# Attention over 16 heads per batch: one loop per group of four heads against one sequence of 320 units

**Profiler page.** The page is one execution under the profiler, slowest core; times in us unless marked ns, Lnnn a source line. Parts: engine busy times, 40 slices in busy tenths (PEclk is TensorE's granted clock), DMA queues, the critical chain, the costliest instruction groups (busy, mean ns, idle before and its releaser), DMA issues.

```text
span 3316.3 us, 62704 instructions
## 1 busy us (share of the span) xinstructions
PE 2631.9 (79%) x20986; PEld 1476.3 (45%) x21024; DVE 2020.8 (61%) x2933; ACT 1153.3 (35%) x1630; POOL 1184.1 (36%) x937
## 2 busy tenths in 40 slices
PE   6487778787842999998966868778785199999898
PEld 4342455555521555543433345555553145554344
DVE  3559789898767333322635979898875933333254
ACT  1111555555603333322212045545562333333221
POOL 0032667675522000003732257677653200000265
PEclk9589889898876999987987989999888599999699
DMA  5121000000030111113442100000003011111243
GB/s 184 76 67 51 14 10 10 10 0 1 0 127 10 54 63 47 63 58 93 147 136 66 45 19 9 10 15 1 0 0 127 0 52 60 48 63 61 76 128 124
DMA packets 106282, 176.27 MB, mean 53 GB/s; under 512 B 14982, under 2 KB 61063, under 8 KB 103847
## 3 DMA queue, kind: packets, MB, share of 16 engines
q1 hardware_dynamic: 105862, 170.38, 15.6%
q10 hardware_dynamic: 288, 4.19, 0.3%
HBM read 109.39 MB, written 65.01 MB: 53 GB/s over the span
## 4 chain that ended last, share of the span: by engine, by line
PE 64%; DVE 13%; issue 13%; ACT 3%; POOL 3%; DMA 2%; DVEq 2%; SPq 0%; ACTq 0%; POOLq 0%
PE ps L1439 10%; PE ps L1462 10%; PE ps L1338 7%; PE ps L1303 6%; PE ps L1358 6%; PE ps L1540 4%; PE ps L1543 4%; PE ps L1541 3%; DVE row_max L969 3%; ACT p L700 2%; DVE row_max L1023 2%; PE ps L1520 2%; PE ps L1519 2%; PE ps L1452 2%; PE ps L1417 1%
## 5 line engine op out<-in xcount | busy, mean ns | idle before, releaser
L700 ACT ACTIVATE p<-ps 128x1024 f32<-128x1024 f32 (+2 forms) x640 | 565.9, 895 | 326.2 <-PE ps L1358 268.3
L569 POOL TENSOR_TENSOR p_lo<-p 128x1024 f16<-128x1024 f32 (+2 forms) x328 | 578.9, 1778 | 258.1 <-ACT p L700 257.2
L969 DVE TENSOR_REDUCE row_max<-ps 128x512 f32 (+1 forms) x960 | 527.9, 598 | 92.9 <-PE ps L1306 78.2
L613 POOL TENSOR_TENSOR o_th<-o_th,mu_l 128x512 f32<-128x512 f32 x128 | 194.5, 1545 | 1032.1 <-DMA o_th<-logits_scratch 1032.0
L1303 PE MATMUL ps<-k_stack,q_stack 96*128 96x512 f16 (+3 forms) x1280 | 421.7, 368 | 171.3 <-DVE row_max L969 119.3
L998 DVE TENSOR_TENSOR p_lo<-p 128x1024 f16<-128x1024 f32 (+2 forms) x312 | 438.9, 1418 | 81.7 <-ACT p L700 81.6
L1338 PE MATMUL ps<-q_stack,k_stack 97*128 x1280 | 401.9, 389 | 80.0 <-ACT p L700 40.0
L1358 PE MATMUL ps<-v_stack,p 128*128 128x65 f16 x4352 | 376.4, 200 | 16.1 <-DVE p_lo L998 9.2
L1358 PE MATMUL ps<-v_stack,p_lo 128*128 128x65 f16 x4352 | 374.3, 200 | 0.0
L1358 PEld LDWEIGHTS ps<-v_stack,p 128*128 128x128 bf16 x4352 | 332.1, 102 | 82.8 <-issue 17.6
L1358 PEld LDWEIGHTS ps<-v_stack,p_lo 128*128 128x128 f16 x4352 | 315.1, 102 | 43.8 <-issue 10.0
(11 more groups left out here) (218 smaller groups left out, 4353.3 us busy)
## 6 DMA issues: line engine op xcount, KB each, us to landing
logits_scratch<-l_st SPq DMA_DIRECT2D x64, 512.0 KB, 3.4
o_th<-logits_scratch SPq DMA_DIRECT2D x128, 256.0 KB, 3.2
q_stack<-qk_scratch SPq DMA_DIRECT2D x96, 128.0 KB, 2.7
qk_scratch<-o_tl SPq DMA_DIRECT2D x40, 256.0 KB, 2.2
x_scratch<-xf SPq DMA_DIRECT2D x32, 256.0 KB, 2.0
w_sb<-in_L_ffn_W_dram SPq DMA_DIRECT2D x32, 256.0 KB, 2.9
o_th<-in_L_ffn_W_dram SPq DMA_DIRECT2D x32, 256.0 KB
mu_h<-x_scratch SPq DMA_DIRECT2D x8, 1024.0 KB, 8.0
```

Source lines behind the costliest of these rows:

```text
L569: pool.tensor_tensor(p_lo[:, k % 4, 0:w], p32[:, k % 4, 0:w], p_hi[:, k % 4, 0:w], ALU.subtract).then_inc(lo_pool, 1)
L700: act.activation(p32[:, k % 4, 0:w], scores_of(k, w), ACT.Exp, scale=SM_SCALE).then_inc(exp_done, 1)
L969: dve.reduce_max(row_max[:, h, i, p:p + 1], ps[:, 5 + m % MAX_BANKS, 0:w], AX.X).then_inc(a_max, 1)
```

**Timings so far.**

| | us |
|---|---|
| time, median of 3 runs (3293.29 to 3301.6) | 3296.35 |
| time of the profiled execution | 3318.16 |
| its span | 3316.3 |
| PE busy in the span (20986 matmuls) | 2631.9 |
| DVE busy | 2020.8 |
| POOL busy | 1184.1 |
| ACT busy | 1153.3 |

**Reference program.**

```python
q = q * cos + rotate_half(q) * sin
k = k * cos + rotate_half(k) * sin
qg = q.reshape(b, t, HKV, G, D)                     # B, T, H, HKV, D = 2, 2048, 16, 4, 32; G = 4
attn = jnp.einsum('bikgd,bjkd->bkgij', qg, k) * scale
attn = jnp.where(causal, attn, jnp.finfo(dt).min)
p = jax.nn.softmax(attn.astype(jnp.float32), axis=-1).astype(dt)
out = jnp.einsum('bkgij,bjkd->bikgd', p, v).reshape(b, t, H * D)
return out @ Wo
```

**Change tried.** All 16 heads of a batch become one sequence of 320 units, written out without the loops over heads and groups. The scores of a head's first two units are issued while the last two units of the head before still wait for their values. The maxima are taken for the head that stands four heads later, two tiles with each unit; each head's row of maxima is made, transposed and stored by itself. Rows and transposed outputs share the ring of three PSUM banks (5, 6, 7) with the tiles of the maxima. The outputs of a group are split and transposed within steps 9 to 17 of the next group's first head, and two buffers hold them in turn. In the part ahead of the attention, the rows of heads 0 to 2 are made between the tiles, in one of the two PSUM slots there, and ScalarE writes the ones of k_stack earlier.

```diff
-WITH_STEP = [list(range(k * NA // NS, (k + 1) * NA // NS)) for k in range(NS)]
+AHEAD = G
+UT = H * NU
+NM = (H - AHEAD) * NA
+ROW_STEP = 1
+SPLIT_STEPS = [9, 10]
+TURN_STEPS = [11, 13, 15, 17]
+MAX_BANKS = (5, 6, 7)
+ROW_AT = [h * NF + 4 for h in range(1, G)]
...
+def maxima_ring():
+
+    at, items = [[] for _ in range(UT)], []
+    for u in range(UT):
+        n, k = divmod(u, NU)
+        if n + AHEAD < H:
+            at[u] += [("unit", n * NA + m) for m in range(k * NA // NU, (k + 1) * NA // NU)]
+        if k == ROW_STEP and n + AHEAD - 1 < H:
+            at[u].append(("row", n + AHEAD - 1))
+        if n and n % G == 0 and k in TURN_STEPS:
+            at[u].append(("turn", (n // G - 1) * 4 + TURN_STEPS.index(k)))
+        items += at[u]
+    bank = {item: MAX_BANKS[v % 3] for v, item in enumerate(items)}
+    held = {item: items[v - 3] if v >= 3 else None for v, item in enumerate(items)}
+    return at, bank, held
+
+
+ITEMS_AT, RING_BANK, RING_HELD = maxima_ring()
+
+
+def first_ring():
+
+    items = []
+    for u in range(G * NF):
+        if u in ROW_AT:
+            items.append(("row", ROW_AT.index(u)))
+        items.append(("unit", u))
+    slot, before = {}, {}
+    for v, item in enumerate(items):
+        slot[item], before[item] = v % 2, items[v - 2] if v >= 2 else None
+    return slot, before
+
+
+FIRST_SLOT, FIRST_BEFORE = first_ring()
...
+        o_sums = (o_sb[:, :, :], w_l[:, :, :].rearrange("p k n -> p (k n)").bitcast(F32)[:, 0:T].rearrange("p (t n) -> p t n", t=NT))
+        o_h, o_l = (w_h[:, 2 * part:2 * part + 2, :].rearrange("p k n -> p (k n)")[:, 0:T].rearrange("p (t n) -> p t n", t=NT) for part in range(2))
...
+                def maxima_stored(g, h):
+
+                    sp.wait_ge(c_act, b * H + g * G + h + 1)
+                    settle(sp)
+                    load(q_stack[SROWS:KROWS, g % 2, h, :], max_t[:, :], c_row)
...
+                def attend():
+                    for u in range(UT):
+                        for n, j in ended(u - 2 - LAG):
+                            evacuate(n, j)
+                        w = width(UNITS[u % NU][1])
+                        act.wait_ge(s_ps, b * UT + u + 1)
+
+                        act.wait_ge(pv_done, b * UT + u + 1)
+                        act.activation(p32[:, u % 4, 0:w], scores_of(u, w), ACT.Exp, scale=SM_SCALE).then_inc(exp_done, 1)
+                        for kind, i in (ITEMS_AT[u - 1] if u else []):
+                            if kind == "row":
+                                maxima_row(i, RING_BANK[kind, i])
+                            elif kind == "turn":
+                                outputs_quarter(i // 4, i % 4, RING_BANK[kind, i])
+                    evacuate(H - 1, 3)
...
+                    if n == N_FIRST - 1:
+                        act.activation(k_stack[SROWS:KROWS, :, :].rearrange("p g t -> p (g t)"),
+                                       onesf[SROWS:KROWS, 0:1].to_broadcast([1, HKV * T]), ACT.Copy)
+                    if n in (N_FIRST + 2, N_FIRST + 5, N_FIRST + 8):
+                        r = (n - N_FIRST) // 3
+                        maxima_row(r, 2 * FIRST_SLOT["row", r])
+                attend()
+                for q in range(4):
+                    outputs_quarter(HKV - 1, q, q)
...
+                def maxima_row(r):
+
+                    dve.reduce_max(max_sb[:, :], row_max[:, :, :], AX.X).then_inc(c_dve, 1)
+                    dve.wait_ge(c_dve, 2 * (b * H + r) + 1)
+                    if r:
+                        dve.wait_ge(c_ps, b * H + r)
+                    dve.tensor_scalar(neg_max[:, :], max_sb[:, :], -1.0, None, ALU.mult).then_inc(c_dve, 1)
+
...
+                def attend():
+                    for u in range(UT + 5):
+                        for n, j in ended(u - 4 - LAG):
+                            sums_inverse(n, j)
+                        if u >= UT:
+                            continue
+                        n, k = divmod(u, NU)
+                        if not ON_POOL[n // G][k]:
+
+                            w = width(UNITS[k][1])
+                            dve.wait_ge(exp_done, b * UT + u + 3)
+                            dve.tensor_tensor(p_lo[:, u % 4, 0:w], p32[:, u % 4, 0:w], p_hi[:, u % 4, 0:w],
+                                              ALU.subtract).then_inc(lo_dve, 1)
+                        for kind, i in ITEMS_AT[u]:
+                            if kind == "unit":
+                                take_maximum(i)
+                        if n and n % G == 0 and k in SPLIT_STEPS:
+                            split_outputs(n // G - 1, SPLIT_STEPS.index(k))
+                        if k == NU - 1 and n + AHEAD < H:
+                            dve.wait_ge(a_max, b * NM + (n + 1) * NA)
+                            maxima_row(n + AHEAD)
+                    sums_inverse(H - 1, 3)
...
+                def split_outputs(g, part):
                     u = b * HKV + g
+                    if part == 0:
+
+                        dve.wait_ge(o_done, (u + 1) * (4 * G) + 2)
+                        if g:
+                            dve.wait_ge(ot_ps, u * 4)
+                        dve.tensor_copy(o_h, o_sums[g % 2]).then_inc(o_split, 1)
...
-                def attend(g):
-
-                    u = b * HKV + g
-                    pe.wait_ge(c_row, (u + 1) * 16)
-
-                    pe.wait_ge(ot_done, u * 4 + 1)
-                    if g == 0:
-                        pe.wait_ge(ld_q[1], b * (6 * NCH * 16) + 3 * NCH * 16)
-                    settle(pe)
-                    with pe.Fori(0, G) as h:
-                        n = u * G + h
...
-                        scores(0)
-                        scores(1)
-                        for k in range(NS):
-                            if g + 1 < HKV:
-                                for m in WITH_STEP[k]:
-
-                                    pe.wait_ge(a_max, ((b * (HKV - 1) + g) * G + h) * NA + MAX_HELD[m] + 4)
-                                    score_rows(g + 1, h, *MAX_UNITS[m], 5 + m % MAX_BANKS).then_inc(a_ps, 1)
-                            if k + 2 < NU:
-                                scores(k + 2)
-                            if k >= LAG:
-                                values(k - LAG)
...
+                def ring_free(item):
+
+                    held = RING_HELD[item]
+                    if held and held[0] == "unit":
+                        pe.wait_ge(a_max, b * NM + held[1] + 1)
+                    elif held and held[0] == "row":
+                        pe.wait_ge(c_act, b * H + held[1] + 1)
+                    elif held:
+                        pe.wait_ge(ot_done, b * (HKV * 4) + held[1] + 2)
+
+                def scores(u):
+                    n, k = divmod(u, NU)
+                    g, h = divmod(n, G)
+                    j, tiles = UNITS[k]
+                    if k == 0:
+                        pe.wait_ge(c_row, (b * H + n + 1) * 16)
+
...
+                def attend():
+
+                    pe.wait_ge(first_max, (b + 1) * (G * NF) + 2)
+                    pe.wait_ge(pj_sb, (b + 1) * NPJ)
+                    pe.wait_ge(ld_q[1], b * (6 * NCH * 16) + 3 * NCH * 16)
+                    scores(0)
+                    scores(1)
+                    for u in range(UT + LAG):
+                        for kind, i in (ITEMS_AT[u] if u < UT else []):
+                            if kind == "unit":
+                                n = i // NA + AHEAD
+                                if i % NA == 0 and n // G >= 2:
+                                    pe.wait_ge(ld_q[n // G % 2], b * (6 * NCH * 16) + 3 * NCH * 16 + (n % G + 1) * 48)
+                                ring_free((kind, i))
+                                score_rows(n // G, n % G, *MAX_UNITS[i % NA], RING_BANK[kind, i]).then_inc(a_ps, 1)
+                        if u + 2 < UT:
+                            scores(u + 2)
+                        if u >= LAG:
+                            values(u - LAG)
+                        for kind, i in (ITEMS_AT[u] if u < UT else []):
+                            if kind == "row":
+                                ring_free((kind, i))
+                                maxima_row(i, RING_BANK[kind, i])
+                            elif kind == "turn":
+                                ring_free((kind, i))
+                                turn_quarter(i // 4, i % 4, RING_BANK[kind, i])
...
+                        if u in ROW_AT:
+                            r = ROW_AT.index(u)
+
+                            pe.wait_ge(first_max, b * (G * NF) + FIRST_BEFORE["row", r][1] + 3)
+                            maxima_row(r, 2 * FIRST_SLOT["row", r])
+                        held = FIRST_BEFORE["unit", u]
+                        if held and held[0] == "row":
+                            pe.wait_ge(c_act, b * H + held[1] + 1)
+                        else:
+                            pe.wait_ge(first_max, b * (G * NF) + (held[1] + 3 if held else 2))
```

(116 more changed lines are left out.)

146 lines of the change are left out of this document (36 added, 110 removed).

**Outcome.** New time over old: 0.9577, so faster.

| | before | after |
|---|---|---|
| time, median (lowest to highest), us | 3298.97 (3293.29 to 3303.46) | 3160.39 (3156.84 to 3162.09) |
| ratio, 95% interval | | 0.9577 (0.9558 to 0.9596) |
| span of the profiled execution, us | 3316.3 | 3160.0 |

The profiled execution of before was about 20 us slower than its median, so differences between the two traces are somewhat larger than those of the medians.

What follows compares the result with a forecast made beforehand. VectorE was taken to pace groups 0 to 2, standing still at joins. Per batch, 33 us there, 7 at the start and 5 in group 3, less 4 for rows, gave 41, 82 for both: 3214 us, range 3165 to 3262.

Steps and rivals of the forecast that it cites:

- VectorE paces groups 0 to 2: In groups 0 to 2 VectorE sets the pace: busy 130.15 of the first group's 148 us, TensorE 120.89.
- Once the gaps shrink VectorE is busy 95% of the time: Groups 0 to 2: with shrunken gaps VectorE is busy 95% of the time, giving about 142 us per group.
- VectorE's work stays, about 135.5 us per group: In groups 0 to 2 VectorE's work stays, per group: 130 us, 3.5 of splits and some 2 of rows.
- 40 to 45 us per batch in the three groups, of which 33 were counted: Groups 0 to 2 give 40 to 45 us per batch; 33 counted, as in-order waits on three banks keep some.
- The heads' joins cost VectorE's idle time: Between heads, ScalarE waits 4.75 us for final values before the next head's first exponential; VectorE then lacks new exponentials.
- The joins of groups: Between groups 0 and 1 ten microseconds pass with VectorE busy 4.45, for maxima, rows and splits.
- The start gains 7, the rows in the first part cost 4: Before the first exponential: the 7.02 us copy of ones leaves the path, gaining about 7; first-part rows cost about 4.
- Group 3 gains 5: Group 3, where no engine reaches 82%, gains about 5 us per batch from its three joins.

**Why the prediction was right in direction and fell short in size.**

Main cause of the measured outcome: in the groups with maxima VectorE sets the pace, and the change cut both its idle time and its work. In the first batch's attention the profiled time fell by 80.8 us; VectorE's idle time fell from 84.2 to 26.3 us and its busy time from 484.9 to 462.1 us. Two steps, put back into the changed kernel, undo 87 of the 139 us: with each head's first scores held back again until the last values of the head before (drained heads) it took 3210.8 instead of 3160.4 us, and with a head's 40 tiles of maxima spread as before as well, so that four stand in the two steps ahead of that join, 3247.4 us.

- *VectorE paces groups 0 to 2.* Right, and supported by a run: in the kernel before, with GpSimd's low halves cut to 16 columns, VectorE's low halves took 33.7 instead of 45.4 us in the second group, the group 137.2 instead of 153.9 us, and the kernel 3231.8 instead of 3299.5 us. VectorE's busy time fell by 12.6 of the group's 16.7 us; GpSimd's shorter operations and a granted clock of 0.96 instead of 0.89 are in the rest.
- *Once the gaps shrink VectorE is busy 95% of the time.* Right: 126.07 of 131.8 us in the second group, 96%.
- *VectorE's work stays, about 135.5 us per group.* This step failed. The work was 119.7, 126.1 and 125.8 us in the three groups. The 32 low halves of the second group fell from 45.4 to 37.1 us with the same shapes, because they ran beside GpSimd's for 8.4 us instead of 23.5: 2.24 us for one that was held up so, 1.22 us for one that wasn't. At 95% the forecast work would have taken 142 us; the group took 131.8. That the order of the work decides this was shown by moving it alone: with drained heads the low halves took 42.5 us beside GpSimd's for 15.6, and with the tiles of maxima spread as before as well 46.2 us, beside them for 20.4.
- *40 to 45 us per batch in the three groups, of which 33 were counted.* Three times the 16 us that were worked out per group are 48, not 40 to 45. The 158 us that they were taken from hold 3.9 us ahead of the first exponential; from first exponential to first exponential the groups took 154.2, 153.9 and 150.4 us, and 142.6 us for each leave 31 us. So the 33 fit the prediction's own premises, but by luck: the waits on the ring of three banks, for which it took something off, came to 4.2 us of VectorE's time in the second group after the change. The three groups gave 71 us in the first batch (458.5 to 387.1).
- *The heads' joins cost VectorE's idle time.* Half right. With drained heads, and nothing else changed, the kernel took 50 us more than the changed one. But VectorE's idle time in the second group rose by 1.3 us only, its low halves by 5.4: there the drained join cost chiefly by moving the low halves of the two engines onto each other.
- *No term for the loops.* The kernel before with its loops over heads written out took 3273.3 us, 26 us less; the sum had nothing for it.
- *The joins of groups.* Their ten microseconds were weighed like lost time. With the splits and turned outputs put back there, on top of drained heads, the kernel took 3227.2 instead of 3210.8 us: 16 us in six joins, under 3 us each, with 130.7 and 131.3 us of work for VectorE in the second group.
- *The start gains 7, the rows in the first part cost 4.* The 7 us of ones did leave the path, but the first part grew: its last copy ends 11 us later, and the first exponential stands at 341.9 instead of 340.9 us. The net was 1 us lost instead of 3 gained; which of the rows' waits made it so was not tried.
- *Group 3 gains 5.* It gave 9.4 us in the first batch (110.6 to 101.2), and TensorE's busy time there fell by as much, from 91.07 to 81.63 us, with a granted clock of 0.97 instead of 0.82. The sum had no term for the clock. No run changed the clock by itself, so its share of the gain, here and in VectorE's idle time of the other groups, stays open. It does not explain what drained heads cost: the clock was 0.98 with them in the second group, and 0.97 without.

The term that carries most of the miss is VectorE's work. In the three groups of the first batch it was 371.6 us where the sum had 406.5, 35 us less; about 7 of these only moved into group 3, with splits and maxima that now fall there. The groups gave 38 us more than the 33 that were counted.

**What to carry to other kernels.**

When an engine paces a stage, ask not only where it stands still but whether its instructions have a length of their own: the spread of one shape's durations (here 1.2 to 2.2 us) is slack that a change of order can give or take. A join that looks like idle time can cost mostly by shifting two engines' work onto each other, as here; put it back alone and read busy and idle time apart. And be careful with work for the pacing engine in steps in which nothing else is under way: four of a head's 40 tiles of maxima, moved back into the two steps of a drained join, cost 37 us, while VectorE's idle time in the second group stayed at 6 to 7 us and its work grew by 4.9.

**What the runs showed of the hardware.**

VectorE's low half of 128x1024, an operation with two inputs in SBUF, took 1.22 us where GpSimd made next to none of its own, and 2.24 us when it started 0.7 us into one of GpSimd's. Of the three that GpSimd made in a row there, the first took 1.89 us, the second, which started while VectorE's was under way, 2.87, and the third 1.89 again. The Trainium skill, "GPSIMD Engine Reference", Key points, says that GpSimd shares its SBUF interfaces with VectorE and that they contend when VectorE's instruction has two SBUF inputs; the trace agrees, with 2.24 against 1.22 us. VectorE's maxima, which read PSUM, kept a mean of 597 to 601 ns in the second group of all kernels, with GpSimd busy for 108 or for 31 us of the group.

Writing the loop over four heads out, which a batch turns 16 times on each engine, gave 26 us, about 0.8 us for each of 32 turns if all of it is theirs. With the loop, the weight loads waited for issue for 0.5 to 0.6, 0.8 and 1.9 us within 8 us behind a turn from one head to the next; without it, these waits are gone. The Trainium skill, "Advanced Engine Details and Errata", Control Flow Timing, has a compare-and-branch at about 108 ns, which would make 3.5 us of 32 turns, an estimate; the measured 26 us are more, so branches alone don't make them up.

TensorE's granted clock was, in the kernel before, 0.50 from 491 to 501 us and 0.70 over the first ten microseconds of the second group, behind a join in which TensorE had been busy for about half of the time, and 1.00 over the first ten of that group in the changed kernel, which has no such gap.
